# A transformer block on eight cores: position bias laid out by TensorE, weight tails split on GpSimd, and a new order of work

### What does this kernel compute?

```python
h = patchify(x) @ W.T + b + pos_embed            # 64 images, 36 patches of 768
h = concat([cls_tok, h], 1)                      # 37 tokens of 192

# attention 1: 8 heads of 96, on the normalised tokens
q, k, v = (einsum('bse,hed->bhsd', ln(h), w) for w in (w_q, w_k, w_v))
rel = rel_emb[..., 0].sum(-1)                    # 8 heads x 199 distances
logits = einsum('bhqd,bhkd->bhqk', q, k) * 96**-0.5 + rel[:, key - query + 99]
h = h + einsum('bhsd,hde->bse', softmax(logits) @ v, w_o)

# routed block, on normed = ln(ln(h), g1, b1)
scores = sigmoid(normed @ Wr + br)
mask = the 6 tokens of each image with the lowest score
attn_out = attention(normed; Wq + bq, Wk + bk, Wv + bv; 12 heads of 16) @ Wo + bo
w = scores / (sum(scores) + 1e-6)
pooled = einsum('bl,bld->bd', w, normed)
mix_out = (normed + scores[..., None] * pooled[:, None, :]) @ Wm + bm
merged = where(mask, attn_out, mix_out)
h3 = normed_input + merged                       # normed_input = ln(h)
out = h3 + gelu(ln(h3, g2, b2) @ W1 + bf1) @ W2 + bf2
return h + out
```

### What does the change do?

- The position product, which adds position and bias to the tokens, comes ahead of the patch products, as the one that starts the sum; `exp_pos` is loaded first by ScalarE's queue. The second half of `w_tok` and the identity move to SyncE's queue.
- The 14 products of zeros (`keep_warm`) are gone; the 7 of `warm_up` stay.
- The position bias stays on the chip. Six products with shifted slices of the identity lay the sums out in coarse steps of 7 (`slide_sums`), ScalarE copies them, and seven products with shifted, repeated identities made by GpSimd lay out the fine steps (`lay_windows`). The store, the load, two memsets and the flip product are gone.
- The tails of `w_b` and `w_f` are subtracted by GpSimd and not by VectorE. Its own `split_w_b_lo` and `split_w_f_lo` come later in its order.
- The bias of the routed values is no longer added by VectorE. It goes through the output projection once, as a row: two small products `bv @ Wo` are copied into the row of `w_o2` that meets the ones in `ctx2`. Values and mix then leave PSUM in one copy by ScalarE (`vm2`).
- The identity is added to `spread` (now by VectorE), so that the mix is one product and not two.
- The last 10 rows of the output are stored through ScalarE's queue.
- The orders of all engines, the banks and the waits for them are new.

```diff
@@ sync
             for part in range(2):
+                if part == 1:
+                    c = slice(PC // 2, PC)
+                    sp.dma_start(w_tok[:, c], a["w_tok"][:, c]).then_inc(ld_wtok[1], 16)
                 for g in range(G):
                     c = x_half(g, part)
                     sp.dma_start(x_t[:, c], a["x_t"][:, c]).then_inc(ld_x[part][g], 16)
+            c = slice(*CONST["ident"])
+            sp.dma_start(const[:, c], a["consts"][:, c]).then_inc(ld_ident, 16)
...
-            sp.wait_ge(sums_written, 16)
-            sp.wait_ge(windows_zeroed, 2)
-            row = a["bias_sums"]
-            row = bass.AP(tensor=row.tensor, offset=row.offset, ap=[[1, TOKP], [RELW, H1], [1, TOK]])
-            sp.dma_start(windows[0:TOKP].rearrange("p (h k) -> p h k", h=H1), row).then_inc(windows_read, 16)
@@ gpsimd
+            def lay_shifts():
+                pool.wait_ge(ld_ident, 16)
+                at = ident[0:SPREAD, 0:TOK]
+                moved = bass.AP(tensor=at.tensor, offset=at.offset, ap=[at.ap[0], [1, FINE], [0, IMAGES[0]], [1, TOK]])
+                pool.tensor_copy(shifts[:].rearrange("p f (b t) -> p f b t", b=IMAGES[0]), moved).then_inc(shifts_ready, 1)
...
+            def split_w_b_tail():
+                pool.wait_ge(probs_ready, 1)
+                pool.wait_ge(wb_hl_hi, 1)
+                pool.tensor_tensor(w_b_hl[E1:], w_b1[:], w_b_hl[0:E1].bitcast(F32), ALU.subtract).then_inc(wb_hl_ready, 1)
+                pool.wait_ge(wb_hl_ready, 1)
+
+            def split_w_f_tail():
+                pool.wait_ge(probs_ready, 2)
+                pool.wait_ge(wf_hl_hi, 1)
+                pool.tensor_tensor(w_f_hl[E1:], w_f1[:], w_f_hl[0:E1].bitcast(F32), ALU.subtract).then_inc(wf_hl_ready, 1)
+                pool.wait_ge(wf_hl_ready, 1)
@@ gpsimd, order
             ln1(1)
+            lay_shifts()
             split_w_v(0)
             ln1(2)
             split_w_qk(0, 0)
             split_w_qk(0, 1)
             split_w_qk(0, 2)
-            split_w_qk(1)
+            split_w_v(1)
             lay_bias(0)
             lay_bias(1)
             lay_bias(2)
-            split_w_v(1)
+            split_w_qk(1)
             split_w_b_hi()
             softmax_norm(0, 0)
-            split_w_b_lo()
+            split_w_b_tail()
+            split_w_f_hi()
             softmax_norm(0, 1)
+            split_w_f_tail()
             softmax_norm(1, 0)
             softmax_norm(1, 1)
-            split_w_f_hi()
             softmax_norm(0, 2)
-            split_w_f_lo()
             softmax_norm(1, 2)
             ln2(0)
             ln2_outer(0)
+            split_w_b_lo()
             normed(0)
...
             merge(0)
             softmax_2(1)
-            keep_mask(2)
+            split_w_f_lo()
             softmax_2(2)
@@ scalar
+            def copy_slid():
+                act.wait_ge(sums_slid, 1)
+                act.copy(slid[:], bank(SLID_BANK, SPREAD, 0, H1 * COARSE)).then_inc(slid_copied, 1)
...
+            def store_last():
+                g = G - 1
+                wide = ROWS[g] // 16 * 16
+                act.wait_ge(y_ready, G)
+                act.dma_start(a["out"][AT[g] + wide:LIVE], y[wide:ROWS[g], g]).then_inc(y_stored, 16)
@@ vector
-            def split_w_b():
-                dve.wait_ge(wb_hl_hi, 1)
-                dve.tensor_tensor(w_b_hl[E1:], w_b1[:], w_b_hl[0:E1].bitcast(F32), ALU.subtract).then_inc(wb_hl_ready, 1)
...
-            def bias_v2(g):
...
-                dve.tensor_tensor(v2[0:n, g], bank(VM_BANK[g], n, 0, E), bv[0:n], ALU.add).then_inc(v2_ready, 1)
+            def lay_spread(g):
+                n = ROWS[g]
+                dve.wait_ge(share_done, g + 1)
...
+                dve.scalar_tensor_tensor(out=spread[0:n, g, 0:n], in0=mine[0:n, g, 0:n], scalar=share[0:n, g:g + 1], in1=ident[0:n, 0:n],
+                                         op0=ALU.mult, op1=ALU.add).then_inc(spread_ready, 1)
@@ vector, order
             moments1(0)
+            ln1(0)
             moments1(1)
-            ln1(0)
+            sum_rel()
             ln1(1)
-            sum_rel()
             moments1(2)
...
@@ tensor
-            def keep_warm(i):
-                pe.matmul(bank(ZERO_BANK[i], 128, 0, 128), warm[:], warm[:], start=True, stop=True)
+            def positions(g):
+                n = ROWS[g]
+                pe.wait_ge(ld_pos, 16)
+                pe.matmul(bank(TOK_BANK[g], n, 0, E), exp_pos[:, 0:n], exp_pos[:, GT:], start=True, stop=False)
...
+            def slide_sums():
+                pe.wait_ge(ld_ident, 16)
+                pe.wait_ge(rel_summed, 1)
+                out = bank(SLID_BANK, SPREAD, 0, H1 * COARSE).rearrange("p (h c) -> p h c", h=H1)
+                for c in range(COARSE):
+                    at = FINE * (COARSE - 1 - c)
+                    mm = pe.matmul(out[:, :, c], ident[0:REL, at:at + SPREAD], rel_sums[:], start=True, stop=True)
+                mm.then_inc(sums_slid, 1)
+
+            def lay_windows():
+                pe.wait_ge(shifts_ready, 1)
+                pe.wait_ge(slid_copied, 1)
+                out = bank(REP_BANK, GT, 0, H1 * COARSE * FINE).rearrange("p (h c f) -> p h c f", h=H1, c=COARSE)
+                for n in range(FINE):
+                    mm = pe.matmul(out[:, :, :, FINE - 1 - n], shifts[:, n], slid[:], start=True, stop=True)
+                mm.then_inc(rep_done, 1)
...
+            def bias_o2():
...
+                for k in range(2):
+                    mm = pe.matmul(bank(BVO_BANK, 1, 0, E), bv[:, k:k + 1], w_o2[0:EH, k], start=(k == 0), stop=(k == 1))
...
-                pe.matmul(out, ident[0:n, 0:n], m2[0:n, g], start=True, stop=False)
                 pe.wait_ge(spread_ready, g + 1)
-                pe.matmul(out, spread[:, g, 0:n], m2[:, g], start=False, stop=True).then_inc(mix_done, 1)
+                pe.matmul(out, spread[:, g, 0:n], m2[:, g], start=True, stop=True).then_inc(mix_done, 1)
@@ tensor, order (first part)
             warm_up()
-            keep_warm(0)
...
+            positions(0)
+            positions(1)
+            positions(2)
             tokens(0, 0)
...
             tokens(1, 0)
...
             tokens(0, 1)
             tokens(1, 1)
             tokens(2, 0)
-            keep_warm(12)
+            turn_n1(0)
             tokens(2, 1)
-            turn_n1(0)
-            turn_rel()
+            slide_sums()
             turn_n1(1)
-            keep_warm(13)
+            lay_windows()
             values(0, 0)
             turn_n1(2)
             values(1, 0)
             queries_keys(0)
             queries_keys(1)
             queries_keys(2)
+            values(0, 1)
+            values(1, 1)
+            scores(0, 0)
+            values(2, 0)
+            scores(0, 1)
             queries_keys(3)
-            repeat_bias()
-            scores(0, 0)
-            scores(0, 1)
             queries_keys(4)
             queries_keys(5)
-            values(0, 1)
-            values(1, 1)
+            turn_probs(0, 0)
+            values(2, 1)
             scores(1, 0)
...
```

More of the change, by code:

```diff
@@ L48 @@
 NEG = -1e30
-RELP, TOKP, WIN = 80, 48, 80
-RELW = TOKP + TOK - 1
+RELP = 80
+FINE, COARSE = 7, 6
+SPREAD = TOK + FINE - 1
 MIXP = GT + 1
 CONST, _at = {}, 0
-for _name, _n in (("ident", 128), ("flip", GT), ("apart", GT), ("same", GT), ("lower", GT), ("slot", GS), ("headq", HC), ("own", EH), ("own_last", EH)):
+for _name, _n in (("ident", 128), ("apart", GT), ("same", GT), ("lower", GT), ("slot", GS), ("headq", HC), ("own", EH), ("own_last", EH)):
     CONST[_name] = (_at, _at + _n)
@@ L81, in vit_block @@
         vecs = sb("vecs", [128, VEC_COLS])
-        bq, bk = vecs[0:EH, 0:2], vecs[0:EH, 2:4]
-        br, b_ff1 = vecs[:, 4:5], vecs[:, 5:]
+        bq, bk, bv = (vecs[0:EH, 2 * n:2 * n + 2] for n in range(3))
+        br, b_ff1 = vecs[:, 6:7], vecs[:, 7:]
         br_neg = sb("br_neg", [128, 1])
         rows = sb("rows", [MIXP, len(ROWNAMES), E])
-        g1, b1, w_r, bv, g2, b2, b_ff2 = (rows[0:GT, n] for n in range(len(ROWNAMES)))
+        g1, b1, w_r, g2, b2, b_ff2 = (rows[0:GT, n] for n in range(len(ROWNAMES)))
         warm = sb("warm", [128, 128])
@@ L95, in vit_block @@
         rel = sb("rel", [RELP, H1, D1])
-        rel_sums, rel_row = sb("rel_sums", [REL, H1]), sb("rel_row", [H1, RELW])
-        windows = sb("windows", [WIN, H1 * TOK])
+        rel_sums = sb("rel_sums", [REL, H1])
+        shifts, slid = sb("shifts", [SPREAD, FINE, GT]), sb("slid", [SPREAD, H1 * COARSE])
         bias_rep = sb("bias_rep", [GT, H1, TOK])
@@ L183, in bank @@
             return pair[n // 2][0:p, n % 2, lo:lo + cols]
[L185 to L199, removed]
+        TOK_BANK, N1_BANK = (6, 0, 1), (7, 6, 7)
+        SLID_BANK, REP_BANK = 2, 5
+        BVO_BANK = 1
+        V_BANK = ((3, 6), (0, 7), (5, 1))
+        QK_PAIR = (3, 1, 2, 0, 2, 1)
+        SCORE_BANK = (3, 2, 3, 2, 7, 5)
+        PT_BANK = (0, 0, 6, 3, 2, 6)
+        CTX_BANK = (0, 7, 6, 5, 4, 3)
```

(201 more changed lines are left out.)

293 lines of the change are left out of this document (124 added, 169 removed).

### What does the profiler show before the change?

The page is one execution under the profiler, slowest core; times in us unless marked ns, Lnnn a source line. Parts: engine busy times, 40 slices in busy tenths (PEclk is TensorE's granted clock), DMA queues, the critical chain, the costliest instruction groups (busy, mean ns, idle before and its releaser), DMA issues.

```text
span 88.8 us, 1789 instructions; the slowest of 8 cores (87.4 to 88.8 us)
## 1 busy us (share of the span) xinstructions
PE 80.4 (91%) x585; PEld 74.1 (83%) x585; DVE 55.4 (62%) x161; ACT 45.7 (51%) x160; POOL 40.8 (46%) x72
## 2 busy tenths in 40 slices
PE   5999799599998993999999899999889999999960
PEld 5999698379997963999998899998778989999940
DVE  0000048889980999999999999879984787130110
ACT  0700006589635496299572431867586688537000
POOL 7000022859309847846984758504534696000000
PEclk9999999999999999999999999999999999999999
DMA  2999999943899998000000000000000000011011
GB/s 15 299 161 236 261 222 241 236 148 59 239 227 230 233 215 231 15 0 0 4 0 0 0 7 4 0 0 0 0 0 0 7 0 0 0 25 25 0 38 26
DMA packets 4569, 7.55 MB, mean 85 GB/s; under 512 B 1120, under 2 KB 2873, under 8 KB 4560
## 3 DMA queue, kind: packets, MB, share of 16 engines
q1 hardware_dynamic: 4016, 6.68, 32.0%
q10 hardware_dynamic: 544, 0.76, 3.6%
HBM read 7.21 MB, written 0.23 MB: 84 GB/s over the span
## 4 chain that ended last, share of the span: by engine, by line
PE 48%; DVE 24%; DMA 9%; issue 7%; ACT 4%; POOL 4%; SPq 1%; DVEq 0%
DMA x_t<-in_x_t 9%; PE pair L1552 7%; DVE logits L877 3%; PE pair L1314 3%; DVE w_qk_hl L851 3%; PE pair L1164 2%; DVE probs_t L892 2%; POOL bias L388 2%; DVE negmax L880 2%; ACT logits L601 2%; DVE qk L869 2%; PE pair L1238 2%; PE pair L1539 2%; PE pair L1446 2%; PE pair L1543 2%
## 5 line engine op out<-in xcount | busy, mean ns | idle before, releaser
L601 ACT ACTIVATE logits<-logits,negmax 111x111 f32<-111x111 f32 (+1 forms) x24 | 8.8, 367 | 5.2 <-DVE negmax L880 5.1
L1314 PE MATMUL pair<-w_o,ctx_t 96*111 96x192 f32 (+1 forms) x48 | 8.5, 327 | 0.0
L818 DVE BATCH_NORM_STATS2 stats<-pair 111x6 f32<-111x192 f32 (+1 forms) x3 | 1.1, 361 | 11.2 <-PE pair L1168 11.2
L1314 PEld LDWEIGHTS pair<-w_o,ctx_t 96*111 96x111 f32 (+1 forms) x48 | 7.3, 165 | 0.2
L396 POOL TENSOR_TENSOR probs<-logits,den_inv 111x444 f32<-111x444 f32 (+1 forms) x6 | 5.0, 842 | 5.2 <-DVE den_inv L885 5.2
L1164 PE MATMUL pair<-w_tok,x_t 128*111 128x192 f32 (+1 forms) x36 | 6.9, 328 | 0.5 <-DMA x_t<-in_x_t 0.5
L372 POOL TENSOR_TENSOR rstd<-ve,power 111x1 f32<-111x1 f32 (+1 forms) x3 | 2.0, 674 | 10.9 <-DVE ve L822 10.9
L1552 PE MATMUL pair<-w_ff,x_t 128*111 128x192 f32 (+1 forms) x36 | 6.4, 328 | 0.0
L1268 PEld LDWEIGHTS pair<-qk 96*111 96x111 f32 (+1 forms) x48 | 4.7, 167 | 1.9 <-issue 1.7
L1164 PEld LDWEIGHTS pair<-w_tok,x_t 128*111 128x111 f32 (+1 forms) x36 | 5.5, 165 | 0.9 <-DMA x_t<-in_x_t 0.7
L1268 PE MATMUL pair<-qk 96*111 96x111 f32 (+1 forms) x48 | 4.9, 251 | 1.4 <-DVE qk L869 1.4
(11 more groups left out here) (196 smaller groups left out, 263.1 us busy)
## 6 DMA issues: line engine op xcount, KB each, us to landing
w_qk<-in_w_qk SPq DMA_DIRECT2D x2, 384.0 KB, 8.2
x_t<-in_x_t SPq DMA_DIRECT2D x4, 166.5 KB, 6.8
w_tok<-in_w_tok ACTq DMA_DIRECT2D x2, 288.0 KB, 5.0
w_o<-in_w_o SPq DMA_DIRECT2D x1, 576.0 KB, 5.3
w_ff<-in_w_ff SPq DMA_DIRECT2D x1, 576.0 KB, 10.0
w_v<-in_w_v SPq DMA_DIRECT2D x2, 192.0 KB, 7.5
w_qk<-in_w_qk SPq DMA_DIRECT2D x2, 192.0 KB, 9.5
w_qk<-in_w_b SPq DMA_DIRECT2D x1, 384.0 KB, 6.4
```

The costliest lines, as they stand in the source:

```text
L601: act.activation(exp1[0:n, u, i * n:(i + 1) * n], logits[0:n, u, i * n:(i + 1) * n], ACT.Exp, bias=negmax[0:n, u, i:i + 1], accum_out=den1 ...
L1314: mm = pe.matmul(bank(WO_BANK[g], n, 0, E), ctx1_t[:, hd, cols(g)], w_o[:, hd], start=(hd == 0), stop=(hd == H1 - 1))
```

### How fast was the old version?

| what | value |
|---|---|
| time, median of 3 | 90.8 us (89.82 to 91.45) |
| profiled execution | 90.56 us, span of the slowest core 88.8 us |
| spans of the cores | 87.4 to 88.8 us, granted clock 0.995 to 1.0 |
| TensorE busy | 80.4 us, 91% of the span |
| VectorE busy | 55.4 us, 62% |
| ScalarE busy | 45.7 us, 51% |
| GpSimd busy | 40.8 us, 46% |
| chain that ended last | TensorE 48%, VectorE 24%, DMA 9%, issue 7%, ScalarE 4%, GpSimd 4% |
| HBM read, written | 7.21 MB, 0.23 MB |

### What happened to the run time?

The edit cost 5.1% of the run time.

The kernel after takes 95.34 us (94.75 to 95.54, 4 runs) against 90.76 us (89.82 to 91.45, 4 runs) for the kernel before on the same chip: 1.051 times as long, 95% interval 1.045 to 1.056. The forecast was 88.3 us.

The account below looks back on a forecast made before the run. TensorE was taken to bound the kernel from about 17 us to the last product, with loads and one short chain ahead of that. Gains 0.7 + 1.0 + 0.5 + 0.3 = 2.5 us gave 88.3 us, range 86.3 to 91.0.

Parts of the forecast that it names:

- GpSimd takes the tails but does two of its own splits later, so its load beside the softmax stays: On GpSimd beside the softmax: taking the weight tails is offset by doing two splits later; no time was priced for it.
- without the zero products TensorE returns to the first pace: Patch products, some 24 passes, 0.16 us more each without zero products from 4.2 us on: 91.9 us; chance of slower 0.14.
- Net 0.7 us less on TensorE: TensorE's queue after the last loads: products removed, against slid sums and windows (1.4 us) and values' bias (0.65 us) added.
- 1.0 us of the waits back: Scores stand 1.4 us behind VectorE's query and key copy; less VectorE work and the new order return 1.0 us.
- The first normalisation: 0.5 us: Early chain: the first normalisation no longer stands behind the second group's moments, saving 0.5 us.
- The last store: 0.3 us: End of the kernel: the last tail store gets its own queue after the last sum, saving 0.3 us.

### Why was the prediction wrong?

The forecast was a gain of 2.5 us to 88.3 us (range 86.3 to 91.0); measured were 95.3 us, a loss of 4.6 us.

**The main cause.** The change moves one instruction of GpSimd, the subtraction that makes the low part of the routed block's weights (128 x 768, 1.80 us), from beside the softmax to just behind the powers of the second normalisation. There VectorE multiplies by the gain for the first group, with two operands from SBUF, and that product takes 2.47 us instead of 0.42 us. TensorE's next products wait for it, TensorE is busy for only 1.18 of 2 us (cores 1 and 3), and behind that the granted clock falls to 0.50 of full speed for some microseconds on seven of the eight cores. Shown in three ways: moving that one instruction into an idle stretch of GpSimd, with all the rest of the change kept, brought the time from 95.3 to 90.9 us, with the clock at 1.00 from 46 to 60 us on every core; moving it alone to its late place in the kernel before raised 90.8 us to 95.4 us (1.050 times, 1.042 to 1.057, against 1.051 for the whole change); and filling TensorE's gap with products of zeros while the product by the gain still took 2.47 us gave 91.9 us. So of the 4.5 us about 3.4 us are the half clock and about 1 us the delay. What the clock costs is also seen between two cores of one execution of the changed kernel: with the same 1.18 us of work in the 2 us before, core 1 kept its clock and did the next 16 passes in 2.77 us, core 3 lost it and needed 5.33 us, and their spans are 87.4 and 90.5 us. The slowest core, core 0 with 93.7 us, had lost time earlier as well: its clock was 0.79 from 8 to 16 us and 0.72 from 16 to 28 us, and it reached the product by the gain 4.6 us later than core 1 (50.84 against 46.27 us).

That a GpSimd instruction can hold VectorE's back is what the Trainium skill, SBUF — State Buffer, section "Who interferes with whom", states: a VectorE instruction with two SBUF inputs contends with a GpSimd instruction that reads SBUF, because its second input comes through the read interface that the two engines share. The same section says that the order of issue decides which of the two blocks. The trace agrees in that the held product ends 0.2 us after GpSimd's subtraction (48.65 and 48.43 us on core 3). It does not agree neatly on who came first: the product is recorded as starting 0.45 us ahead of the subtraction (46.18 and 46.63 us), and at its usual 0.42 us it would have been done by then. Whether a recorded start is off no run here shows. The pairing of place and length is shown, the port as its reason is not: it is the page's explanation.

**The step that failed: "GpSimd takes the tails but does two of its own splits later, so its load beside the softmax stays".** Beside the softmax the load did not grow: from 28 to 46 us GpSimd was busy for 13.6 us before and 12.2 us after (core 1). But the step priced the moved splits as GpSimd's time only, at nothing, and left out what the two engines beside it do at the new place. There the move cost 4.6 us (the kernel before with that one split late, 95.4 against 90.8 us): 2.05 us more for VectorE's product, and TensorE at half clock behind it. The trace of the kernel before shows that the place was a tight one: TensorE's next products wait for this chain of the normalisation, and GpSimd's next instruction there was 0.36 us long.

**The rival named: "without the zero products TensorE returns to the first pace".** The mechanism is real, its size and place were off. It was put at 3.6 us, over the patch products (24 passes at 0.16 us more each, which is 3.8 us and would have given 92.1 us, not 91.9). Taking the zero products out of the kernel before cost 1.5 us (1.017 times, 1.013 to 1.022), and putting them back into the changed kernel (94.0 us, 1.045 times before) gained 0.5 us by the ratios to the kernel before and 1.3 us by the times, which is not clear of the noise. With the zero products out of the kernel before the clock fell early on five cores, on four of them from 16 to 28 us, behind the patch products. Four cores also fell there in the changed kernel with the zero products back, and what starts those falls stays open. So the rival was under half of what was priced, and in addition to the main cause, not instead of it. The forecast's slower case named a falling clock, but not this one: that the result came out slower does not bear that rival out. The chance of 0.14 for slower covered one way only; the second place where TensorE could run dry was not looked for.

**"Net 0.7 us less on TensorE".** The two new sets for the position bias were put at 1.4 us and measured 2.1 us at full clock (12 passes of 8 columns in 0.63 us, 14 passes of 48 columns in 1.49 us). The products for the values' bias were put at 0.65 us and took about 0.8 us. So 2.9 us were added against the 2.7 us to be taken away: the net is about zero, and the term of 0.7 us was mis-sized by all of itself. The busy time agrees in that TensorE's work did not shrink: over the whole span, at full clock, it was 80.4 us before and 81.0 us with the zero products back and the subtraction moved (core 3 of both).

**"1.0 us of the waits back".** The wait of 1.4 us for VectorE's copy of queries and keys is gone. From 28 to 46 us TensorE of core 1 stood idle for 1.5 us before and 0.1 us after. The term is borne out there, if anything too small; what it is worth in the time was not tested alone.

**"The first normalisation: 0.5 us".** The step itself came true and its gain did not. With the zero products back and the subtraction moved, the first group was normalised at 13.0 us against 14.4 us before (core 1 of both), but the first values started at 18.0 against 17.4 us: the windows of the position bias, and before them VectorE's sums for them, now end last there.

**"The last store: 0.3 us".** From the start of the last sum to the end of the span it was 3.0 us before (85.78 to 88.8 us) and 2.7 us (84.32 to 87.0 us) with the zero products back and the subtraction moved. The size agrees, though it was not tested alone.

With both repairs, the zero products back and the subtraction moved, the kernel took 89.2 us, 0.990 times before (0.984 to 0.996), and its cores that kept their clock spanned 86.0 to 86.8 us, each 1.4 to 2.8 us less than the same core before. So the part of the forecast that rests on instructions and waits gave 0.8 us in the time, and an estimate from these spans is 1.4 us or more where no clock falls. That is not what the change as made can show. One more subtraction of GpSimd, now between two softmaxes of the routed block (1.77 us), lies on the chain that ended last even in the repaired kernel; that it costs time there was not tested.

### What carries over to other kernels?

Before moving a GpSimd instruction to where GpSimd has time, look at what VectorE does in the same microseconds: a 1.80 us subtraction beside a product with two SBUF operands turned its 0.42 us into 2.47 us. Then ask whether TensorE would run dry behind it: here the delay itself cost about 1 us, and the half clock behind it 3.4 us more. Eight products of zeros in the gap kept the clock at 1.00 there when the order was left as it was. The time is that of the slowest core, so it is enough that one of the eight falls: read the granted clock of every core and every stage, and take the core that kept its clock as the measure of what the order itself is worth.

### What did the runs show of the hardware that was not expected?

The clock fell without one long wait of TensorE: in the changed kernel waits of 0.24 and 0.55 us around two short products, within 2 us that were busy for 1.18, preceded 0.50 on core 3, and the same stretch left core 1 at 1.00. With the subtraction late in the kernel before, one wait of 2.3 us preceded the fall on the slowest core. The Trainium skill, TensorE: Matmul & The Clock Gate, section "What's actually happening", states that half rate is the default and that activity lifts it, with two levels, 1.2 and 2.4 GHz. The rows agree with the two levels: on core 3 after the change the stretches from 51 to 56 us have 0.50 and those from 58 us on 1.00, and the 16 passes of the output projection that follow the gap are recorded at 524 ns each, against 326 ns for the same 16 before.

Which cores fall differs from one execution to the next: in four executions of the changed kernel the slowest spanned 93.0 to 93.8 us each time, but it was core 0, core 0, core 1 and core 2.

Short products were dear: at full clock, 14 passes of 48 columns took 1.49 us, 106 ns each, and 12 passes of 8 columns 0.63 us, 52 ns each, where passes of 192 columns come at 163 ns (6 in 0.98 us).
